# Attention scores of a vision tower: two heads at a time in two row groups of TensorE, instead of one head after the other

### What does this kernel compute?

```python
# first attention (layer "a" of the kernel): H, DH = 16, 64
scores = jnp.einsum('bhid,bhjd->bhij', q * scale, k)
probs = jax.nn.softmax(scores, axis=-1)
attn = jnp.einsum('bhij,bhjd->bihd', probs, v)
...
# second attention (layer "b"): H, HD = 16, 16, HKV = 4
scores = jnp.einsum('bhqd,bhkd->bhqk', q, k) / math.sqrt(HD)
mask = jnp.tril(jnp.ones((Tt, Tt), bool))
att = jax.nn.softmax(jnp.where(mask, scores, NEG), axis=-1)
y = jnp.einsum('bhqk,bhkd->bhqd', att, v)
```

### What was edited?

`scored` says which heads a slot scores: in layer a two heads in each even slot, none in each odd one; in layer b head 0 alone, then the pairs (1, 2) to (13, 14) in the odd slots, then head 15 alone. The matmuls of the two heads alternate, each head with its own rows of the array and its own bank. The wait for the banks covers both, so it is now for the exponentials of the head two before the first of the pair. The number of matmuls, their shapes and the instructions of the other engines stay.

```diff
+def scored(layer, n):
+    if layer == "b" and n in (0, H - 1):
+        return [n]
+    return [n, n + 1] if n % 2 == (layer == "b") else []
...
-        s_full = shared("s_full", a_score=1, b_score=1)
+        s_full = shared("s_full", **{f"{layer}_score.{n}": len(scored(layer, n)) for layer in "ab" for n in range(H)})
...
-            def score_bank(p, n):
-
-                pe.wait_ge(s_exp.sem, s_full.at(p, 3 + 1 - place_gap(p, n)))
-                return S_BANKS[place(p, n)]
+            def score_banks(p, heads):
+
+                pe.wait_ge(s_exp.sem, s_full.at(p, 3 + 1 + max(k - place_gap(p, n) for k, n in enumerate(heads))))
+                return [S_BANKS[place(p, n)] for n in heads]
...
             def a_score(p, n):
-                if n % 2 == 0:
-                    g_used(p, 1, ("qk_proj", n // 2))
-                bank = score_bank(p, n)
-                rows = slice(64 * (n % 2), 64 * (n % 2) + 64)
+                heads = scored("a", n)
+                if not heads:
+                    return
+                g_used(p, 1, ("qk_proj", n // 2))
+                pair = score_banks(p, heads)
                 for t in range(NT):
-                    last = pe.matmul(bank[:, t * T:(t + 1) * T], qk_t[rows, n // 2, 0, t * P:(t + 1) * P],
-                                     qk_t[rows, n // 2, 1, :], start=True, stop=True)
-                last.then_inc(s_full.sem, 1)
+                    for k, bank in enumerate(pair):
+                        rows = slice(64 * k, 64 * k + 64)
+                        last = pe.matmul(bank[:, t * T:(t + 1) * T], qk_t[rows, n // 2, 0, t * P:(t + 1) * P],
+                                         qk_t[rows, n // 2, 1, :], start=True, stop=True)
+                        if t == NT - 1:
+                            last.then_inc(s_full.sem, 1)
...
             def b_score(p, n):
-                bank = score_bank(p, n)
-                g, s = divmod(n, 4)
-                rows = slice(32 * s, 32 * s + HD)
-                pe.matmul(bank[:], ident_bf[:], causal_bf[:], start=True, stop=False, skip_group_check=True)
-                pe.matmul(bank[:, 0:P], qk_gt[rows, g, 0:P], qk_gt[rows, 4, 0:P], start=False, stop=True,
-                          skip_group_check=True)
-                pe.matmul(bank[:, T:2 * T], qk_gt[rows, g, P:2 * P], qk_gt[rows, 4, :], start=False,
-                          stop=True, skip_group_check=True).then_inc(s_full.sem, 1)
+                heads = scored("b", n)
+                if not heads:
+                    return
+                pair = score_banks(p, heads)
+                for bank in pair:
+                    pe.matmul(bank[:], ident_bf[:], causal_bf[:], start=True, stop=False, skip_group_check=True)
+                for t, keys in enumerate((P, T)):
+                    for head, bank in zip(heads, pair):
+                        g, s = divmod(head, 4)
+                        rows = slice(32 * s, 32 * s + HD)
+                        last = pe.matmul(bank[:, t * T:t * T + keys], qk_gt[rows, g, t * P:(t + 1) * P],
+                                         qk_gt[rows, 4, 0:keys], start=False, stop=True, skip_group_check=True)
+                        if t == NT - 1:
+                            last.then_inc(s_full.sem, 1)
```

### Where does the old version spend its time?

One profiled execution on the slowest core, in us unless ns is written; L12 is line 12 of the kernel. 1 busy time (PEld: TensorE's weight loads), 2 busy tenths in 40 slices (PEclk: granted clock), 3 DMA queues, 4 the chain that ended last, 5 costly groups with the idle time before them and its releaser, 6 DMA issues.

```text
span 3100.9 us, 46705 instructions
## 1 busy us (share of the span) xinstructions
PE 2816.5 (91%) x16776; PEld 2217.1 (71%) x16898; DVE 1087.6 (35%) x2299; ACT 1196.3 (39%) x3645; POOL 391.5 (13%) x486
## 2 busy tenths in 40 slices
PE   5667899999999999999999999999999999999988
PEld 4555667777677777777777777777777777777766
DVE  7952323323232423223332434233232324233221
ACT  3222233434334353434343353424343353434332
POOL 0000020201102020201102020101102020102020
PEclk8677777888789898778897898878888798888876
DMA  6452121111020212112120202111110202111100
GB/s 174 123 131 55 35 48 38 38 32 48 18 65 15 49 35 42 35 29 52 32 48 15 57 27 42 35 33 47 32 48 19 56 23 42 35 38 38 28 4 4
DMA packets 349051, 136.68 MB, mean 44 GB/s; under 512 B 294020, under 2 KB 335876, under 8 KB 348740
## 3 DMA queue, kind: packets, MB, share of 16 engines
q1 hardware_dynamic: 347524, 129.11, 17.0%
q10 hardware_dynamic: 1280, 4.20, 0.5%
HBM read 70.37 MB, written 64.23 MB: 43 GB/s over the span
## 4 chain that ended last, share of the span: by engine, by line
PE 86%; issue 4%; DVE 4%; DMA 2%; ACT 2%; SPq 1%; POOL 1%; DVEq 0%; POOLq 0%; ACTq 0%
PE bank L866 44%; PE bank L737 11%; PE bank L952 10%; PE bank L1089 5%; PE bank L1087 4%; PE bank L985 4%; PE bank L1000 2%; PE bank L814 2%; PE bank L1105 1%; PE bank L1086 1%; PE bank L826 1%; PE bank L792 1%; DVE arena L1653 1%; DVE arena L1574 1%; DVE arena L1636 1%
## 5 line engine op out<-in xcount | busy, mean ns | idle before, releaser
L1660 DVE TENSOR_REDUCE negmax<-bank 128x2 f32<-128x512 f32 x512 | 351.6, 689 | 971.2 <-PE bank L952 670.7
L866 PE MATMUL bank<-arena 128*128 128x64 f32 (+2 forms) x3200 | 539.7, 309 | 19.8 <-DVE arena L1653 18.2
L866 PEld LDWEIGHTS bank<-arena 128*128 128x128 f32 x3200 | 495.2, 226 | 43.1 <-DVE arena L1653 23.2
L737 PE MATMUL bank<-ident,arena 128*128 128x128 f32 x2342 | 430.3, 315 | 84.4 <-DMA arena<-x0s 20.8
L1298 ACT ACTIVATE arena<-bank 128x512 f32<-128x512 f32 (+1 forms) x512 | 280.6, 548 | 545.9 <-PE bank L737 545.7
L737 PEld LDWEIGHTS bank<-ident,arena 128*128 128x128 f32 x2342 | 318.7, 162 | 237.1 <-issue 145.0
L1292 ACT ACTIVATE arena<-bank,negmax 128x256 f32<-128x256 f32 (+1 forms) x1024 | 448.3, 449 | 8.9 <-DVE negmax L1660 8.5
L952 PE MATMUL bank<-arena 64*128 64x256 f32 x1024 | 320.7, 438 | 0.0
L1814 POOL TENSOR_TENSOR rstd<-ve,minus_half 128x2 f32<-128x2 f32 x96 | 81.4, 848 | 1588.6 <-DVE ve L1551 1327.7
L952 PEld LDWEIGHTS bank<-arena 64*128 64x128 f32 x1024 | 188.0, 204 | 37.9 <-issue 2.8
L1292 ACT ACTIVATION_READ_ACCUMULATOR arena<-bank,negmax 128x1 f32 x1024 | 214.5, 209 | 0.0
(11 more groups left out here) (209 smaller groups left out, 3506.8 us busy)
## 6 DMA issues: line engine op xcount, KB each, us to landing
values_d<-arena SPq DMA_DIRECT2D x32, 512.0 KB, 3.8
arena<-values_d SPq DMA_DIRECT2D x32, 512.0 KB, 3.2
heads_d<-arena SPq DMA_DIRECT2D x64, 256.0 KB, 2.1
arena<-heads_d SPq DMA_DIRECT2D x32, 512.0 KB, 5.4
experts_d<-arena SPq DMA_DIRECT2D x16, 512.0 KB, 2.8
arena<-experts_d SPq DMA_DIRECT2D x16, 512.0 KB, 4.2
x0s<-arena ACTq DMA_DIRECT2D x16, 256.0 KB, 5.7
fc_fold<-arena SPq DMA_DIRECT2D x4, 1024.0 KB, 9.9
```

The lines of the kernel that those rows point to most:

```text
L737: return pe.transpose(o, i, ident[0:k, 0:k])
L866: last = pe.matmul(o, lhs(i), rhs(i), start=(i == 0), stop=(i == n - 1))
L1660: dve.tensor_reduce(negmax[:, place(p, n), :], S_BANKS[place(p, n)][:].rearrange("p (t j) -> p t j", t=NT), AX.X, ALU.max, negate=True).th ...
```

### What were the times without the change?

| | |
|---|---|
| median of 3 runs | 3129.23 us |
| profiled execution | 3102.72 us, span 3100.9 us |
| mean granted TensorE clock | 0.827 |
| TensorE matmuls busy | 2816.5 us (91%) |
| TensorE weight loads busy | 2217.1 us (71%) |
| ScalarE, VectorE, GpSimd busy | 1196.3, 1087.6, 391.5 us |
| the chain that ended last, by engine | TensorE 86%, issue 4%, VectorE 4%, ScalarE 2%, DMA 2% |
| the chain, by line | `product` (L866) 44%, `transpose` (L737) 11%, scores a (L952) 10%, scores b (L1089, L1087, L1086) 5%, 4% and 1% |

### What happened to the run time?

The edit saved 7.5% of the run time.

The changed kernel takes 2897.39 us (median of 4 runs, 2872.73 to 2915.05), the kernel before 3130.97 us beside it (4 runs). The ratio is 0.9251, with a 95% interval of 0.9177 to 0.9324: 234 us less. The forecast was 3007 us, in a range of 2910 to 3105 us.

What follows compares the result with a forecast made beforehand. The prediction took TensorE, with matmuls busy for 91% of the span, to bound the kernel. Overlap gaining 280 us, less 123 us of pair-start waits and 35 us passed on, left 122 us: 3007 us, range 2910 to 3105 us.

Steps and rivals of the forecast that it cites:

- the pair costs what one head cost: Score products of both layers: two row groups overlap about twofold, giving back 160 + 151 us, of which 280 us are taken.
- the new wait takes back 0.7 us per pair start: TensorE waits for exponentials of the head two before, at 11 of 16 pair starts a sequence: 123 us.
- 35 us more for waits passed on: Waits passing on to the turns, as ScalarE has less TensorE work to hide behind: 35 us.
- the 122 us of the prediction: Whole kernel: net gain forecast from the overlap less both kinds of wait, 280 - 123 - 35 us.
- the clock stays as it was, or falls more often: TensorE's granted clock: no term in the sum; the slower case had a mean of 0.80 in place of 0.827.
- the strongest way to the slower side: Idle stretches and thinner work lower TensorE's clock; with waits at every pair start about 3160 us; slower: chance 0.13.
- The named danger: TensorE's clock falls more often from 1.00 to 0.50, so its bound time grows by some 3%.

### Why was the prediction wrong in size?

**The main cause.** The change gained 234 us (3130.97 to 2897.39 us) because two score products in different row groups of the array run at once: layer a's scores hold TensorE for 146.8 us instead of 320.7 us. With the pairs, banks and waits kept, but a product over all rows between the two heads, the kernel took 3510.26 us instead of 2906.74 us. The 2906.74 us are those of the same pairs without that product, the heads one after the other. The gain reaches the end in two ways: a direct one, and a drop of TensorE's clock that no longer occurs.

**That the pair costs what one head cost: right.** Eight records took 1.13 us, as four did before. The prediction took 280 us for it, in both layers together. A fair measure is a kernel without the drop of the clock: with four transposes a sequence done three times over in the kernel before, the drop was gone and the score products were the old ones. From that kernel to the changed one TensorE's busy time fell from 2794.9 to 2528.7 us. Less the 14 us of useless transposes (0.87 us a sequence), that is about 252 us. Layer a's scores went from 293.5 to 146.8 us in this; of the 174 us between the kernels before and after (320.7 to 146.8 us), 27 us were the lower clock.

**That the new wait takes back 0.7 us per pair start: right in kind, with too many of them.** It was put at 11 of 16 pair starts a sequence, 123 us, with 35 us more for waits passed on. TensorE waited 117 times, 0.67 us each, 77.9 us, and 33.5 us at the turns; less the 8 us that were there before, 104 us instead of 158 us. There are 15 pair starts a sequence and not 16, and only about one in two finds the exponentials still running. In layer b 43 score starts fell at half the clock, and only one of them waited. In layer a nearly all pair starts fell at full clock and 58 of 128 waited; what sets these apart was not looked into. A wait that the prediction did not have made up for part of this: TensorE presumably came earlier to `v_mix`, a product ahead of layer a's heads, and waited there 32.1 us for VectorE instead of 15.3 us. All the time in which TensorE is not busy grew by 138 us (246.0 to 384.5 us) against the kernel without the drop. So the direct part, 252 less 138 us, comes to 114 us, close to the 122 us of the prediction.

**That the clock stays as it was, or falls more often: wrong, and this step carried the size.** The sum had no term for the clock, and the prediction named it only as the strongest way to the slower side: short idle stretches would make it fall more. The mean granted clock rose instead, from 0.827 to 0.848. Before, 6 of 13 rounds had a stretch of 17 us at 1.2 GHz amid layer a's heads, which made a round 10 to 14 us longer; after, none had. With this drop alone taken out of the kernel before, by useless transposes in the idle 1.03 us ahead of it, the kernel went from 3135.54 to 3037.39 us, a gain of 98 us. From there to the changed kernel it is 140 us, of which 14 us are the useless transposes and 126 us the direct part (114 us by the profiled executions). The 98 and the 126 us make 224 of the 234 us. So the forecast of 122 us was right for the direct part alone; what it lacked were the 98 us of the clock, with an interval of 74 to 126 us. One of the four executions with the useless transposes took 3099.01 us at a mean clock of 0.828, the other three 3030.85 to 3042.70 us at 0.845 to 0.849: the time goes with the clock.

**The named danger was real, though not here.** The waits at the pair starts, put into the kernel before without the overlap, lowered the mean clock to 0.777 in the profiled execution and cost 240 us (3360.27 us), of which the waits themselves are 81 us. In the full change the drop stays away, and the two layers differ in this: with the pairs of layer a alone the kernel took 2972.55 us (from 3120.01) and had no such drop; with the pairs of layer b alone it took 3137.96 us, no gain at all, and had the drop in 12 of 13 rounds.

**What stays open.** Why the drop stays away with layer a's pairs was not taken apart. The idle time ahead of it is shorter there (19 waits for that bank last 8.6 us in all instead of 18.2 us), and more rows work at once; neither was shown to be the reason. The same idle time of 1.03 us stood in rounds of the kernel before with and without the drop. The shorter idle time isn't enough by itself: with the two heads kept apart it was 8.0 us, and 8 of 13 rounds still had a drop, which began 56 to 62 us after the start of `v_mix` (46 us in the kernel before).

### What carries over to other kernels?

Products over 64 or 16 rows were worth issuing next to each other here, in different row groups and into different banks. The gain outweighed the waits at the pair starts, and the order within the pair made no difference (2906.74 against 2897.39 us), while one full-row product within each pair undid everything (3510.26 us). On a kernel that TensorE bounds, work out the direct sum first, and then look at which stretches run at 1.2 GHz in some rounds and not in others: the difference of such rounds prices a term that can be as large as the direct one and can go either way. Where an idle microsecond of TensorE stands just ahead of such a drop, filling it is a cheap test. And busy times before and after are best compared between kernels at the same clock, or the clock's share is booked twice.

### What did the runs show of the hardware that was not expected?

- TensorE overlaps row groups beyond neighbouring instructions. With the two heads in program order (four records of one, then four of the other), the pairs still took 1.14 us, and layer a's scores were busy for 148.7 us against 146.8 us with the heads alternating. The Trainium skill, page "TensorE: Matmul & The Clock Gate", section "Part 3: Packing small matmuls — row/col tiling", says that matmuls start and end strictly in program order. In this run the first records of the second head started 13 ns after those of the first, ahead of three records that stand before them in the program, so here the measurement decides.
- Useless work made a kernel faster: sixteen times eight more transposes made it 98 us faster, and in the profiled execution the granted clock stayed at 1.00 where it had fallen to 0.50 in 6 of 13 rounds. The Trainium skill, page "TensorE: Matmul & The Clock Gate", section "Part 1: The HAM clock gate", says that "the default state is throttled, and activity releases the throttle"; the run agrees in direction.
- The busy share of a stretch doesn't tell its clock: in stretches of 15 us amid layer a's heads the kernel before was busy for 15.00 us both at 0.50 and at 1.00, and the changed kernel for 13.04 us at 1.00.
- A wait's price isn't its length: with the waits at the pair starts alone in the kernel before, 81 us more of waits cost 240 us. In the profiled execution TensorE was not busy for 73 us more, and busy for 218 us more with the same matmuls, at a mean clock of 0.777 instead of 0.827.
